# Masked attention over 4096 nodes: the scores of the last tile are computed one place earlier

## The edit

TensorE computes the scores of tile 31 directly after those of tile 30, and then weighs tiles 29, 30 and 31. In the stage of tile 31, ScalarE makes the probabilities before it scales the low part of tile 29; VectorE masks tile 31, splits its `p_lo`, and only then finishes tile 29; SyncE issues the transposes of tile 31 before the store of tile 29 and the load of the residual of tile 30. The work itself is the same.

```diff
@@ sync, stage
                 if exists(i + 2):
                     load_edges(i + 2, r % 2)
+                if is_last(i):
+                    turn_tile(i, r % 2)
                 if exists(i - 2):
                     store(i - 2)
                 if exists(i - 1):
                     load_residual(i - 1)
-                if exists(i):
+                if exists(i) and not is_last(i):
                     turn_tile(i, r % 2)
@@ scalar, stage
                 par = r % 2
+                if is_last(i):
+                    probabilities(i, par)
+                    scale_low_part(i - 2, par)
+                    return
@@ vector, stage
                 par = r % 2
-                if is_tile(i, TILES):
+                if is_last(i):
+                    for j in range(PIECES):
+                        mask(i, par, j)
+                    bias_for_exp(i, par, PIECES - 1)
+                    invert_sums(i - 1, 1 - par)
                     for g in range(PIECES):
-                        split_p_lo(TILES - 1, 1 - par, g, last_lo_ready)
+                        split_p_lo(i, par, g, last_lo_ready)
+                    finish(i - 2, par)
+                    return
@@ tensor, stage
-                if exists(i):
+                if exists(i) and not is_last(i):
                     scores(i, r)
-                    if r == GT - 1 and not is_last(i):
+                    if r == GT - 1:
                         pe.wait_ge(g_ready, n + 2)
                         project_g(n + 1)
+                if is_tile(i, TILES - 2):
+                    scores(i + 1, r + 1)
```

## What the kernel has to compute

```python
# x: 4096 x 256 f32, adj: 4096 x 4096 bool, Wq, Wk, Wv: 256 x 256 f32
h = jnp.maximum(_layernorm(x, axis=-1), 0.0)
q, k, v = h @ Wq.T, h @ Wk.T, h @ Wv.T
mask = adj.T
scores = jnp.where(mask, q @ k.T, -1e30)
attn = jax.nn.softmax(scores, axis=1)
attn = jnp.where(mask, attn, 0.0)
out = x + attn @ v
```

## Where the time went without the edit

| | |
|---|---|
| time, median of 3 runs | 744.91 us (742.88 to 745.3) |
| profiled execution | 745.34 us, span 743.5 us, granted clock 0.998 |
| TensorE busy | 727.1 us, 98% |
| ScalarE busy | 472.9 us, 64% |
| VectorE busy | 286.5 us, 39% |
| GpSimd busy | 283.7 us, 38% |
| chain that ended last | TensorE 86%, SyncE's queue 1%, DMA 1% |

### One profiled run, no edit

How to read it: one execution, slowest core, us unless ns; L and a number is a source line. 1 busy time by engine, 2 the same in 40 slices (tenths; PEclk the granted TensorE clock), 3 DMA queues, 4 the chain that set the end, 5 groups by cost and what they waited for, 6 DMA issues and landing times.

```text
span 743.5 us, 12422 instructions
## 1 busy us (share of the span) xinstructions
PE 727.1 (98%) x4038; PEld 399.5 (54%) x4038; DVE 286.5 (39%) x650; ACT 472.9 (64%) x618; POOL 283.7 (38%) x152
## 2 busy tenths in 40 slices
PE   8789999999999999999999999999999999999997
PEld 7456455555555554555555554555555555555556
DVE  4976614333223334333233333323243333223343
ACT  3665957566776666577765666776665667756642
POOL 1443462234444333344442333444422344443320
PEclk9999999999999999999999999999999999999999
DMA  7220878568764666676664667656665777666656
GB/s 256 70 65 1 140 166 157 128 149 157 142 129 111 137 134 138 141 153 124 139 130 107 138 141 155 141 118 137 135 133 114 154 155 147 112 118 139 107 114 123
DMA packets 289241, 97.61 MB, mean 131 GB/s; under 512 B 272064, under 2 KB 285120, under 8 KB 289216
## 3 DMA queue, kind: packets, MB, share of 16 engines
q1 hardware_dynamic: 288944, 97.03, 62.3%
q10 hardware_dynamic: 272, 0.26, 0.1%
HBM read 25.95 MB, written 4.19 MB: 41 GB/s over the span
## 4 chain that ended last, share of the span: by engine, by line
PE 86%; SPq 1%; DMA 1%; issue 0%; DVE 0%; ACT 0%; DVEq 0%
PE score_ps L862 41%; PE acc_ps L901 28%; PE acc_ps L902 14%; PE g_ps L855 2%; DMA pT<-p_lo 1%; SPq L307 1%; SPq L312 1%; ACT p_hi L485 0%; PE acc_ps L898 0%; PE acc_ps L899 0%; DVE attn_scaled L695 0%; DVE y L700 0%; ACT score L478 0%; DVE exp_bias L653 0%; SPq L223 0%
## 5 line engine op out<-in xcount | busy, mean ns | idle before, releaser
L377 POOL TENSOR_TENSOR p_lo<-score,p_hi 128x1024 f16<-128x1024 f32 x120 | 256.6, 2140 | 378.5 <-ACT p_hi L485 377.8
L901 PE MATMUL acc_ps<-vv,pT 128*128 128x512 f16 x992 | 324.0, 379 | 0.0
L478 ACT ACTIVATE score<-score,exp_bias,a_norm 128x1024 f32<-128x1024 f32 x128 | 157.4, 1230 | 198.9 <-DVE exp_bias L653 196.6
L902 PE MATMUL acc_ps<-vv,pT 128*128 128x256 f16 x1024 | 279.1, 273 | 0.0
L862 PE MATMUL score_ps<-hT_hi,gT_hi 128*128 128x512 f16 x512 | 152.8, 380 | 8.0 <-DVE hT_lo L602 6.7
L901 PEld LDWEIGHTS acc_ps<-vv,pT 128*128 128x128 f16 x992 | 97.1, 98 | 117.0
L627 DVE CUSTOM_DVE_ANT_0 score<-score_ps,edge_bias 128x1024 f32<-128x1024 f32 (+1 forms) x32 | 38.0, 1190 | 310.3 <-PE score_ps L862 173.5
L862 PE MATMUL score_ps<-hT_lo,gT_hi 128*128 128x512 f16 x512 | 153.1, 381 | 0.0
L862 PE MATMUL score_ps<-hT_hi,gT_lo 128*128 128x512 f16 x512 | 152.8, 380 | 0.0
L627 DVE CUSTOM_DVE_ANT_0 score<-score_ps,edge_bias,row_max 128x1024 f32<-128x1024 f32 (+1 forms) x104 | 125.8, 1211 | 62.6 <-PE score_ps L862 50.6
L485 ACT ACTIVATE p_hi<-score 128x1024 f16<-128x1024 f32 x128 | 135.3, 1057 | 10.7 <-ACT score L478 8.2
(11 more groups left out here) (97 smaller groups left out, 322.0 us busy)
## 6 DMA issues: line engine op xcount, KB each, us to landing
edges<-in_adjT SPq DMA_DIRECT2D x32, 512.0 KB, 3.7
x_res<-in_x SPq DMA_DIRECT2D x32, 128.0 KB, 2.4
out<-y SPq DMA_DIRECT2D x32, 128.0 KB, 2.3
pT<-in_x SPq DMA_DIRECT2D x7, 512.0 KB, 6.9
pT<-p_hi SPq DMA_TRANSPOSE x128, 3.3
pT<-p_lo SPq DMA_TRANSPOSE x128, 3.3
pT<-in_x SPq DMA_DIRECT2D x2, 256.0 KB, 4.4
p_hi<-in_Wk ACTq DMA_DIRECT2D x1, 256.0 KB, 3.9
```

Source lines behind the costliest of these rows:

```text
L377: pool.tensor_tensor(piece(p_lo, g), piece(score(i, par), g), piece(p_hi, g), ALU.subtract).then_inc(lo_ready, 1)
L478: act.activation(piece(score(i, par), g), piece(score(i, par), g), ACT.Exp, bias=exp_bias[:, par:par + 1], scale=a_norm[:, 0:1], accum_out ...
L901: pe.matmul(acc(par), pT[:, par, 0, c, :], vv[:, c, :], start=(c == 0), stop=False)
L902: last = pe.matmul(acc(par)[:, 0:D], pT[:, par, 1, c, :], vv[:, c, 0:D], start=False, stop=(c == CHUNKS - 1))
```

## Measured

The edit hardly moved the run time (-0.22%).

| | before | changed |
|---|---|---|
| time, median of 22 runs each | 745.12 us (742.8 to 745.65) | 743.97 us (741.55 to 744.59) |
| ratio of the changed kernel to before | | 0.9978, 95% interval 0.9968 to 0.9987 |
| span of the profiled execution | 743.5 us | 742.6 us |

The kernel became 0.22% faster. The times of either kernel lie in two groups some 2.5 us apart: of before 2 runs near 742.8 us and 20 with a median of 745.2 us, of the changed kernel 8 near 741.7 us and 14 with a median of 744.3 us. The change moves each group by 0.9 to 1.2 us; the ratio also holds the larger share of low runs, which is taken up at the end.

What follows compares the result with a forecast made beforehand. TensorE was taken to bound the kernel right up to its end. Removing its 1.0 us wait and 0.14 us of issue, 1.1 us together, gave 744.9 - 1.1 = 743.8 us, range 742.4 to 745.3.

Steps and rivals of the forecast that it cites:

- That only idle time could be won: TensorE's weighing of tile 29 and scores of tile 31, 10.40 us each, swap; only idle time behind them can go.
- That the wait goes in full: Weighing of tile 31: TensorE's 1.0 us wait for the last transposed piece of p_lo should vanish entirely.
- the old chain of 17.5 us: Last tile, exponent bias at 719.95 us to last piece's landing at 737.45 us; starting near 709.6 us, landing 727 to 728.
- The sum: Whole kernel: 744.9 - 1.1 = 743.8 us, 0.15% less, with the 3.10 us behind the last matmul unchanged.
- 0.14 us of issue behind it: Issue time behind TensorE's 1.0 us wait in the weighing of tile 31, counted with it as 1.1 us won.
- The way to slower: Masks of tile 31: four pieces each holding TensorE about 1 us would give 748 us; slower by over 0.3%: chance 0.06.

Runs made afterwards that it cites:

- The second profile of the changed kernel: The changed kernel timed once more, unedited, beside the kernel before; profiled execution in the low group; ratio 0.9979 (0.9969 to 0.9989), median 743.43 us against 744.84 us.

## Looking back

### Why the prediction was right

**The main cause.** The change moves the scores of tile 31 ahead of the weighing of tile 29 and takes no work away. TensorE is busy without a gap from 150 us on in both kernels, but for one wait of 1.0 us in the kernel before, in its very last block: the last quarter of the weighing of tile 31 waited for the last transposed piece of p_lo, the remainder of the probabilities. The change removes it, because the scores of tile 31 are ready 10.3 us earlier (exponent bias at 709.70 us, was 719.95 us) and the transposes are issued from 714.0 us on (was 722.7 us). The last piece lands at 727.6 us (was 737.45 us), 9 us before it is wanted. VectorE's first step behind the last matmul moved by 0.98 us, from 740.40 to 739.42 us, and the time fell to 0.9978 of before (0.9968 to 0.9987), predicted 0.9985.

**That only idle time could be won.** The prediction said that the two blocks merely swap, so that no more than TensorE's idle time behind them can go. It held. Scores and weighing took 10.40 us each in either order, and TensorE's sum is 727.1 us in both profiles.

**That the wait goes in full.** It held, and the dates that the forecast gave for the work on tile 31 were met: exponent bias near 709.6 us (709.70), last piece at 727 to 728 us (727.6), finish of tile 29 near 721 us (720.5 to 721.9). That the last piece came to the tenth is partly luck: the forecast moved the old chain of 17.5 us from exponent bias to landing as a whole, and in the changed kernel its parts are others. The first transpose comes 4.3 us behind the exponent bias in place of 2.75 us, as SyncE was issuing the last piece of tile 30 until 713.9 us; the eight issues take 10.4 us in place of 9.7 us; and the last piece lands after 3.2 us in place of 5.06 us. The time did not hang on this, since the piece has 9 us of room. With the scores still early but the transposes put back behind the store of tile 29, so that the last was issued at 731.96 us, the wait was back (0.9 us) and the time that of before (ratio 0.9999, 0.9987 to 1.0011). With the transposes held from 714.0 to 718.1 us the gain stood (0.9983, 0.9972 to 0.9993).

**What the prediction did not see: why there was a wait.** It took the 17.5 us from exponent bias to landing in the kernel before as the length of the chain. But 1.8 us of them were not the chain's own: the last piece took 5.06 us to land where 3.3 us is usual, and with 3.3 us it would have been there at 735.7 us, 0.7 us before TensorE wanted it, even in the old order. The store of tile 30 and the load of the residual of tile 31, issued beside it, were not the reason: held back until the piece had landed, they left its time to land at 4.86 us and the time at 1.0004 of before (0.9993 to 1.0015). What held it was a 16 KB load of TensorE's own instructions at 735 us. With 64 instructions fewer in the last weighing (the product of p_hi with the low half of the values left out of tile 31) the load did not occur, the same piece landed in 3.2 us, the wait was gone, and the kernel with its old order took 0.9986 of before (0.9974 to 0.9999). The rest of the trace of the kernel before agrees: between 200 and 640 us, where no such load ran, none of 163 transposes took over 3.5 us to land. So the wait needed two things together, a last piece with under a microsecond of room and a load that fell on it, and taking either away wins about the same microsecond.

That these loads are TensorE's is read from two things. The run with 64 TensorE instructions fewer, and no other edit, has 13 loads in q8 where before has 14. And in the kernel before, TensorE started 252, 265, 247 and 273 matmuls and weight loads in the four stretches between the last five loads (644.9, 668.1, 692.9, 715.9 and 735.2 us): similar numbers for each 16 KB, where the code lies outside the loop over tiles 4 to 27. The loads cost TensorE itself nothing that the trace of before shows: its one wait after 150 us is the 1.0 us for the transposed piece. What they cost is seen in the transposes beside them.

**The sum.** The prediction took the wait of 1.0 us and 0.14 us of issue behind it, 1.1 us in all. The trace shows 0.98 us: TensorE's idle time of 0.98 us runs up to 737.59 us, so the 0.14 us from the landing at 737.45 us are part of it and were counted twice. The times of either kernel lie in two groups some 2.5 us apart, and each group moved by 0.9 to 1.2 us. The ratio corresponds to 1.6 us (1.0 to 2.4 us); its middle is larger than the trace's figure because 8 of the 22 runs of the changed kernel fell into the low group and 2 of 22 of the kernel before: 6 runs of 22, some 2.5 us lower, are worth 0.7 us. The median, 743.97 us, stands against the forecast of 743.8 us.

**The way to slower** that was named, the masks of tile 31 holding TensorE up because no weighing lies between them and those of tile 30, did not come: VectorE sat idle 1.0 to 1.4 us before each of the four masks, waiting for the scores, and TensorE waited for none of them.

### What to carry to other kernels

Where one engine is busy without a gap, a new order is worth the idle time that it can remove and no more; read that from the waits of the engine first, here 1.0 us of 743. When a wait for a DMA ends such a kernel, compare that transfer's time to land with the median of its kind before calling its chain too long: a landing 1.8 us above the median points to something beside it, and the instruction queue belongs in that look. Whether a block of instructions is loaded while the last transfers are in flight can hang on a few dozen instructions: here 64 fewer took the load away.

### What the runs showed of the hardware that was not expected

**An instruction load slows the transposes that are in flight.** The whole trace of the kernel before shows it. From 200 to 640 us the instruction queue of TensorE is silent, and this is how all 163 transposes of that stretch land, with the only queue that is busy in it:

```profile
DMA to landing us min/median/max: 3.0/3.3/3.5
...
q1 hardware_dynamic: 180799, 59.17, 63.5%
```

Of the 222 transposes issued from 150 us on, 15 took 3.6 to 5.1 us to land, and each of the 15 was in flight when one of six instruction loads ran (near 172.4, 194.4, 644.9, 668.1, 692.9 and 735.2 us) or was issued within 0.4 us of it; the other 207 took 3.0 to 3.5 us. The seventh load of that time, at 715.9 us, found no transpose in flight. A load does not hold every one: a transpose issued at 149.07 us, beside a load, took 1.65 us to issue and landed after 3.1 us. The loads of 8 KB of a second instruction queue, q14, left no such trace: at 151.7 and 702.8 us they fell on transposes that landed after 3.3 and 3.1 us.

In the changed kernel the load at the end finds none, but an earlier one, at 716.5 us, now falls among the transposes of tile 31. The stretch 716:717 us of that trace, and the issue in it (start us, us):

```profile
q1 hardware_dynamic: 725, 0.18, 91.8%
q8 instruction: 1, 0.02, 7.3%
```
```profile
716.80 1.99 SPq L307 DMA_TRANSPOSE pT<-p_hi  x1
```

That issue took 1.99 us in place of 1.25 us, and the pieces issued at 714.03, 715.37 and 716.80 us landed after 4.6, 4.1 and 4.0 us. The second profile of the changed kernel runs 2.8 us earlier as a whole, its load comes at 713.5 to 714 us, and the same three pieces are hit, the first two landing after 5.0 and 4.5 us; the issue of the third:

```profile
713.98 2.40 SPq L307 DMA_TRANSPOSE pT<-p_hi  x1
```

The third landed after 4.5 us. In the run of the changed kernel with the transposes of tile 31 held to 718.1 us, behind that load, none of them took over 3.4 us. The kernel before with 64 TensorE instructions fewer shows the reverse: without the load at 735 us the last piece landed after 3.2 us. By what mechanism a load holds the other queue, no run here tells.

**Two groups of times.** The runs of every kernel here fall into two groups some 2.5 us apart. Only one profile is of the low group, the second one of the changed kernel, and it differs from the others in the first 60 us. Stretches of the kernel before (a span of 743.5 us), and of that profile (739.7 us); the number behind the five busy columns is the granted clock:

```profile
42.00:44.00 2.00, 0.16 (x1) 0.11 (x2) 1.93 (x6) 1.38 (x3) 0.16 (x1) 1.00 0.85 258
44.00:46.00 2.00, 2.00 (x7) 0.73 (x6) 1.47 (x8) 2.00 (x4) 0.00 (x0) 0.59 0.16 25
46.00:48.00 2.00, 2.00 (x7) 0.76 (x6) 0.76 (x2) 0.51 (x1) 1.41 (x1) 0.56 0.87 303
```
```profile
32.00:34.00 2.00, 0.00 (x0) 0.00 (x0) 1.93 (x6) 1.14 (x3) 0.41 (x1) 1.00 0.00 0
34.00:36.00 2.00, 1.91 (x7) 0.81 (x8) 1.75 (x10) 2.00 (x4) 0.00 (x0) 0.78 0.00 0
36.00:38.00 2.00, 2.00 (x6) 0.83 (x5) 0.73 (x2) 0.94 (x2) 1.17 (x1) 0.50 0.00 0
```

In both, TensorE idles for 2.3 us, and then its granted clock falls from 1.00 to 0.50 (the rows that hold the change of level, 0.59 and 0.56 above and 0.78 below, show a mean of both). In the low run that stretch comes about 9 us earlier, and the waits for hT_lo in the scores come to 5.2 us in place of 6.7 us, 1.5 of the 2.9 us between the two profiles of the changed kernel. The idle time alone does not settle it: in the kernel before TensorE also idled 2.3 us up to 35.25 us, and its clock stayed at 1.00. Why the early part takes one course or the other was not tried. The low group held 2 of 22 runs of before beside 8 of 22 of the changed kernel, and when both were timed once more 6 of 35 beside 4 of 12; whether the change has a part in that stays open, and a difference of 1 us can be read only within a group, or from the trace.
